# Second attention: the slot exponentials turned in one transpose, and the causal slot product as three blocks in two row tiles of PE

## The chip, the cores and the metric

The kernel runs on the 8 cores of one Trainium2 chip. Each core takes one of 8 independent sequences of 256 tokens by 256 features and runs the same program; there is no traffic between cores. The metric is the device time in microseconds of the slowest core. A core's engines are PE (TensorE, the matrix engine, with its weight loads shown as PEld), DVE (VectorE), ACT (ScalarE), POOL (GpSimd) and SP (SyncE, which issues the DMAs). Each runs its own instructions in program order and waits on semaphores for the others.

## The reference

Eight residual layers run one after the other. The change lies in the fifth, an attention with 16 heads, 128 wide, and 64 "slots" per head, here cut to what matters (T is 256, M is 64):

```python
q, k, v = heads(hs @ Wq.T), heads(hs @ Wk.T), heads(hs @ Wv.T)      # q, k turned by rope
s = clip(hs @ Ws1.T @ Ws2.T + bs2, -32, 32)                         # (T, M) of each head
es, enz = exp(s), exp(-cumlogsumexp(s, axis=tokens))
A = where(mask, einsum('td,jd->tj', q, k) * scale, 0)
ok = enz * einsum('tj,jm->tm', A, es)
qv = softmax(ok, axis=-1)
W2 = where(mask, einsum('tm,jm->tj', qv * enz, es), 0)              # contraction over 64 slots
o = einsum('tj,jd->td', W2, v)
out = (rmsnorm(o) * g_norm_weight * silu(hs @ Wg.T)) @ Wo.T
```

`mask` is lower triangular. In 128 by 128 blocks of (key, query), three of the four blocks of A and W2 hold anything: key block 0 with query blocks 0 and 1, and key block 1 with query block 1.

## The kernel before

`program` runs a load stage and eight layers; `l1_attention_block` is the fifth. In the profile it lasts from about 292 to 440 us of the span. The order on each engine is written out by hand, as one loop over a step `t` for each engine, in which the heads overlap: step `t` of PE makes the scores of head `t`, the W2 product of head `t-1`, the q and k projection of head `t+2`, the output of head `t-2`, and so on.

PE's step: `scores(t)`, `turn_o(t-2)`, `w2_products(t-1)`, `project_qk(t+2)`, `ok_products(t)`, `o_products(t-1)`, one half of `project_vg(t+1)`, in every fourth step `slots(...)` for the next four heads (called a slot step below: t = 2, 6 and 10), the other half of `project_vg`, `output(t-2)`, `slot_sums(t+1)`, `turn_es(t+1)`, `turn_w(t)`.

DVE's step: `take_sums` (the reciprocal that makes `enz`), the masked copy of A out of PSUM, the masked copy of W2 out of PSUM, `sum_qk(t+1)`, `cos_qk(t+2)`, `low_oT(t-2)`, `shift_ok(t)`, in slot steps `take_slots`, `mean_square(t-1)`, `slot_weights(t)` (it makes `slot_w`, which is qv * enz), `gate_o(t-1)` and `take_g(t+1)`.

ACT's step: `take_wT(t-1)`, `take_oT(t-2)`, the high parts of the weights of head `t+3`, `swap_qk(t+2)`, `square_o(t-1)`, `softmax(t)`, `take_v`, `tanh_g`, `high_wo`, `take_esT(t+1)`.

The parts that the change touches are these. The exponentials `es` of a head are 128 tokens by two token halves `j` by 64 slots. `turn_es` turns the halves one after the other, each into 64 partitions by 128 columns, so `esT` is 64 by 256, and ACT copies it (L1577). `turn_w` (L1460) does the same with `slot_w`, and ACT copies `wT` (L1592). `w2_products` contracts over the 64 partitions of `esT` and `wT` through the helper `causal_products` (L1431), which is also that of the scores: key block 0 against 256 query columns, key block 1 against 128. A product of plain f32 is recorded as two passes, each with a weight load; a transpose is one pass. DVE multiplies by the mask on the way out of PSUM in `masked` (L1750), once for A and once for W2. In the trace `a_w_bank` is the bank of W2 and of the turned `slot_w`, `a_w` (and on DVE `a_w<-`) the masked W2.

Of the kernel before, what the change touches and what calls it, by code (L numbers as in the profile page):

```python
# [15 lines left out]
F32 = mybir.dt.float32  # L16
BF16 = mybir.dt.bfloat16
F32R = mybir.dt.float32r
ALU = mybir.AluOpType
ACT = mybir.ActivationFunctionType  # L20
AX = mybir.AxisListType.X

P = 128
CORES = 8
S, D = 256, 256
KC = D // P
CT = S // P
LN_EPS = 1e-5
CAUSAL = S + P
# [151 lines left out]
def pe_residual(nc, sh, out):  # L181

    nc.tensor.matmul(out, sh.ident[:, :], sh.x[:, :, :], start=True, stop=False, skip_group_check=True)
# [42 lines left out]
def pe_normed_features(nc, sh, pe, banks, done, root=False):  # L226

    ready, count, src = (sh.rooted, sh.roots, sh.normal) if root else (sh.normed, sh.norms, sh.xn)
    for j in range(CT):
        pe.wait_ge(ready, CT * (count - 1) + j + 1)  # L230
        for kc in range(KC):
            last = nc.tensor.transpose(banks[kc][:, j * P:(j + 1) * P], src[:, j, kc * P:(kc + 1) * P], sh.ident[:, :])
            if j == CT - 1:
                last.then_inc(done, 1)
# [1059 lines left out]
def l1_attention_block(nc, sh, loads, following):  # L1294
# [8 lines left out]
    H, DH, M, R = A1_HEADS, 128, A1_SLOTS, A1_LOW  # L1303
# [5 lines left out]
    GROUP = 2 * S // (CT * M)  # L1309
# [9 lines left out]
    slot_done, slot_clipped, es_ready = s("slot_done"), s("slot_clipped"), s("es_ready")  # L1319
    esT_done, esT_ready = s("esT_done"), s("esT_ready")  # L1320
    sum_done, enz_ready = s("sum_done"), s("enz_ready")
    a_done, a_ready, ok_done, ok_read = s("a_done"), s("a_ready"), s("ok_done"), s("ok_read")
    shifted, exps_done, w_ready = s("shifted"), s("exps_done"), s("w_ready")
    wT_done, wT_ready, w2_done, w2_ready = s("wT_done"), s("wT_ready"), s("w2_done"), s("w2_ready")
# [5 lines left out]
    with ExitStack() as ctx:  # L1330
        sb = lambda name, shape, dt=F32: ctx.enter_context(nc.sbuf_tensor(f"a1_{name}", shape, dt))
        ps = lambda name: ctx.enter_context(nc.psum_tensor(f"a1_{name}_bank", [P, 2 * S], F32))
        w, ws1, ws2, rope, masks, gn = loads.w, loads.ws1, loads.ws2, loads.rope, loads.masks, loads.gn
# [7 lines left out]
        qk = sb("qk", [P, 2, 2, S])  # L1341
        v = sb("v", [P, 2, CT, DH])
        tanh = sb("tanh", [P, CT, DH])
        gate = sb("gate", [P, 2, CT, DH])
        slot_in, slot_es = sb("slot_in", [P, CT, GROUP * M]), sb("slot_es", [P, 2, CT, GROUP * M])
        es = lambda h: slot_es[:, h // GROUP % 2, :, h % GROUP * M:(h % GROUP + 1) * M]
        enz = sb("enz", [P, CT, M])
        esT = sb("esT", [M, 2, S])
        a = sb("a", [P, CAUSAL])
        ok, exps, slot_w = sb("ok", [P, CT, M]), sb("exps", [P, CT, M]), sb("slot_w", [P, CT, M])  # L1350
        top, total, inv = sb("top", [P, CT]), sb("total", [P, CT]), sb("inv", [P, CT])
        wT = sb("wT", [M, S])
        w2 = sb("w2", [P, CAUSAL])
        square = sb("square", [P, CT, DH])
        squares, ms, rms = sb("squares", [P, CT]), sb("ms", [P, CT]), sb("rms", [P, CT])
        og = sb("og", [P, CT, DH])
        oT_h, oT_l = (sb(f"oT_{n}", [P, S], F32R) for n in "hl")
        qk_bank, vg_bank, oT_bank, a_bank, w2_bank, o_bank, slot_bank, out_bank = (
            ps(n) for n in ("qk", "vg", "oT", "a", "w2", "o", "slot", "out"))
        vg = vg_bank[:, :].rearrange("p (j a e) -> p j a e", j=CT, a=2)  # L1360
        pair = qk_bank[:, :].rearrange("p (a t) -> p a t", a=2)
        slots3 = lambda bank: bank[:, 0:CT * M].rearrange("p (j m) -> p j m", j=CT)
        sumb, okb = slots3(slot_bank[:, S:2 * S]), slots3(slot_bank)
        slotb = slot_bank[:, :].rearrange("p (j m) -> p j m", j=CT)
        wTb, oTb, esTb = w2_bank[0:M, 0:S], oT_bank[:, 0:S], slot_bank[0:M, 0:S]
        out = out_bank[:, :].rearrange("p (j e) -> p j e", j=CT)
        block = sh.block

# [10 lines left out]
        def _(pe):  # L1379
# [42 lines left out]
                                 skip_group_check=True).then_inc(sum_done, 1)  # L1422

            def turn_es(h):
                for j in range(CT):
                    last = nc.tensor.transpose(esTb[:, j * P:(j + 1) * P], es(h)[:, j, :], sh.ident[:, :])
                last.then_inc(esT_done, 1)

            def causal_products(bank, keys, queries):
                for kb in range(CT):  # L1430
                    last = nc.tensor.matmul(bank[:, kb * S:kb * S + S - kb * P], keys[:, kb * P:(kb + 1) * P],  # L1431
                                            queries[:, kb * P:S], start=True, stop=True, skip_group_check=True)
                return last
# [21 lines left out]
            def turn_w(h):  # L1455
                pe.wait_ge(w_ready, h + 1)
                if h:
                    pe.wait_ge(w2_ready, h)
                for j in range(CT):
                    last = nc.tensor.transpose(wTb[:, j * P:(j + 1) * P], slot_w[:, j, :], sh.ident[:, :])  # L1460
                last.then_inc(wT_done, 1)

            def w2_products(h):
                pe.wait_ge(wT_ready, h + 1)
                causal_products(w2_bank, esT[:, h % 2, :], wT[:, :]).then_inc(w2_done, 1)

            def o_products(h):
                pe.wait_ge(w2_ready, h + 1)
# [26 lines left out]

            pe_normed_features(nc, sh, pe, (qk_bank, vg_bank), xT_banked)
            pe_residual(nc, sh, out)
            pe.wait_ge(x_low, KC)
            pe.wait_ge(xT_ready, KC)
            project_qk(0)  # L1500
            pe.wait_ge(*loads.ws1_in)
            for kc in range(KC):
                last = nc.tensor.matmul(o_bank[0:R, 0:S], ws1[:, kc, :], sh.xT[:, kc, :], start=kc == 0, stop=kc == KC - 1)
# [46 lines left out]
        def _(act):  # L1550
# [18 lines left out]
            def exp_slots(group):  # L1569
                act.wait_ge(slot_clipped, group + 1)  # L1570
                if group >= 2:
                    act.wait_ge(ok_done, (group - 1) * GROUP)
                nc.scalar.activation(slot_es[:, group % 2, :, :], slot_in[:, :, :], ACT.Exp).then_inc(es_ready, 1)

            def take_esT(h):
                act.wait_ge(esT_done, h + 1)
# [133 lines left out]
        def _(dve):  # L1710
# [5 lines left out]
            def cos_qk(h):  # L1716
                if h >= 2:
                    dve.wait_ge(qk_ready, h - 1)
                dve.wait_ge(qk_done, h + 1)
                nc.vector.tensor_tensor(cosed[:, h % 2, :, :], pair,  # L1720
                                        rope[:, 0, :].rearrange("p (a t) -> p a t", a=1).broadcast_to([P, 2, S]),
                                        ALU.mult).then_inc(qk_cosed, 1)

            def sum_qk(h):
                dve.wait_ge(qk_cosed, h + 1)
                dve.wait_ge(qk_sined, h + 1)
                nc.vector.tensor_tensor(qk[:, h % 2, :, :], cosed[:, h % 2, :, :], swapped[:, h % 2, :, :], ALU.add).then_inc(qk_ready, 1)
# [15 lines left out]
            def take_sums(h):  # L1743
                dve.wait_ge(sum_done, h + 1)
                dve.wait_ge(esT_ready, h + 1)
                nc.vector.reciprocal(enz[:, :, :], sumb).then_inc(enz_ready, 1)

            def masked(h, bank, dst, mask, done, ready):
                dve.wait_ge(done, h + 1)
                nc.vector.tensor_tensor(dst[:, :], bank[:, 0:CAUSAL], masks[:, mask, :], ALU.mult).then_inc(ready, 1)  # L1750

            def shift_ok(h):
                dve.wait_ge(ok_done, h + 1)
                dve.wait_ge(enz_ready, h + 1)
                nc.vector.tensor_tensor(ok[:, :, :], okb, enz[:, :, :], ALU.mult).then_inc(ok_read, 1)
                dve.wait_ge(ok_read, h + 1)
                chain.link(nc.vector.tensor_reduce(top[:, :], ok[:, :, :], AX, ALU.max))
                nc.vector.tensor_tensor(ok[:, :, :], ok[:, :, :], wide(top[:, :], M), ALU.subtract).then_inc(shifted, 1)
# [32 lines left out]
            def low_oT(h):  # L1791
                dve.wait_ge(oT_high, h + 1)
                nc.vector.scalar_tensor_tensor(out=oT_l[:, :], in0=oTb, scalar=gn_half[:, 0:1], in1=oT_h[:, :].bitcast(F32),
                                               op0=ALU.mult, op1=ALU.subtract).then_inc(oT_ready, 1)

            for t in range(H + 2):
                if t < H:
                    take_sums(t)
                    masked(t, a_bank, a, 0, a_done, a_ready)
                if 1 <= t <= H:  # L1800
                    masked(t - 1, w2_bank, w2, 1, w2_done, w2_ready)
                if t + 1 < H:
                    sum_qk(t + 1)
                if t + 2 < H:
                    cos_qk(t + 2)
                if t >= 2:
                    low_oT(t - 2)
                if t < H:
                    shift_ok(t)
                if (t + 2) % GROUP == 0 and t + 2 < H:  # L1810
                    take_slots((t + 2) // GROUP)
                if 1 <= t <= H:
                    mean_square(t - 1)
                if t < H:
                    slot_weights(t)
                if 1 <= t <= H:
                    gate_o(t - 1)
                if t + 1 < H:
                    take_g(t + 1)
# [624 lines left out]
```

## Time and profile before

| what | us |
|---|---|
| median of 3 runs (all: 726.32, 727.17, 739.42) | 727.17 |
| the profiled execution, device time | 725.84 |
| its span on the slowest core (core 7) | 724.1 |
| spans of the other cores | 717.2 to 723.4 |
| PE busy | 661.8 |
| DVE busy | 511.4 |
| ACT busy | 467.9 |
| POOL busy | 425.3 |

The device time of the profiled execution stands 1.7 us above its span. Busy times are sums over the whole program, in which eight layers with different limits follow each other; what a change in the fifth is worth has to be read from the 148 us of that layer. Start times in the rows are microseconds from the span's start, on core 7.

### The profile page before, as it was taken

Reading aid. Unit: us, or ns where it says so; the run is one execution under the profiler, and the core shown is the slowest. Engines: PE = TensorE matmul, PEld = TensorE weight load, DVE = VectorE, ACT = ScalarE, POOL = GpSimd, SP = SyncE. Lnnn points to the kernel's source line nnn. Section 1 sums busy time; section 2 is a strip of 40 time slices with the busy share of each in tenths; the row PEclk is TensorE's granted clock in tenths of the full one; section 3 lists DMA queues with packets and bytes.
Section 4 is the critical chain, followed back from the end, with each engine's and each line's share of the span. In section 5 each row is a group of like instructions: output and inputs, shape, how many; then the busy total and the mean of one; then the engine's idle time right before and its main releaser. Section 6 shows DMA issues by size and latency. Waiting matters only on the chain. (4 is left out here: it accounts for less than half of the span.)

```text
span 724.1 us, 12979 instructions; the slowest of 8 cores (717.2 to 724.1 us)
## 1 busy us (share of the span) xinstructions
PE 661.8 (91%) x4436; PEld 573.2 (79%) x4436; DVE 511.4 (71%) x1027; ACT 467.9 (65%) x1145; POOL 425.3 (59%) x321
## 2 busy tenths in 40 slices
PE   5899999998899999889999999995799999999898
PEld 4788869996668998679899977963688788788687
DVE  3787755555725555588888875449799999999544
ACT  3655446662227665556666636559899999999263
POOL 3444246762217663767676437700799899899483
PEclk9999999999999999999999999998799999999999
DMA  8334016671305557012233403714433333322050
GB/s 252 122 119 171 2 45 195 185 268 39 137 1 155 175 161 250 2 37 74 73 96 88 154 0 108 207 38 144 137 96 104 103 97 104 105 96 72 15 161 16
DMA packets 30868, 79.72 MB, mean 110 GB/s; under 512 B 4449, under 2 KB 5729, under 8 KB 30450
## 3 DMA queue, kind: packets, MB, share of 16 engines
q1 hardware_dynamic: 30802, 78.88, 35.5%
q8 instruction: 36, 0.59, 0.3%
q14 instruction: 30, 0.25, 0.1%
HBM read 78.47 MB, written 0.39 MB: 109 GB/s over the span
## 5 line engine op out<-in xcount | busy, mean ns | idle before, releaser
L2148 POOL TENSOR_TENSOR ss_hc<-ss_state,ss_crow 128x1024 f32<-128x1024 f32 x63 | 147.3, 2367 | 47.1 <-DMA ss_crow<-ss_c_rows 28.2
L215 POOL TENSOR_TENSOR f_w_l<-ffn_inputs,f_w_h 128x768 fp32r<-128x768 f32 x84 | 137.2, 1648 | 42.3 <-ACT f_w_h L755 42.3
L2233 DVE TENSOR_TENSOR_SCAN ss_state<-ss_decay,ss_dbu 128x1024 f32<-128x1024 f32 x64 | 141.9, 2268 | 4.4 <-PE ss_dbu L1987 4.2
L2012 PE MATMUL ss_y<-ss_hc,ident 128*128 128x256 f32 x512 | 119.6, 384 | 8.6 <-POOL ss_hc L2148 8.6
L2012 PEld LDWEIGHTS ss_y<-ss_hc,ident 128*128 128x128 f32 x512 | 95.1, 192 | 20.9 <-POOL ss_hc L2148 9.5
L2099 ACT ACTIVATE ss_decay<-ss_dt,ss_a_neg 128x256 f32<-128x256 f32 x256 | 106.4, 494 | 1.2 <-DVE ss_state L2233 1.2
L208 PE MATMUL f_gu<-f_x_h,f_w_h 128*128 128x256 f32 x336 | 97.4, 290 | 3.0 <-POOL f_w_l L215 2.1
L209 PE MATMUL f_gu<-f_x_l,f_w_h 128*128 128x256 f32 x336 | 95.0, 283 | 0.0
L210 PE MATMUL f_gu<-f_x_h,f_w_l 128*128 128x256 f32 x336 | 94.8, 282 | 0.0
L215 POOL TENSOR_TENSOR a_w_l<-attn_inputs,a_w_h 128x512 fp32r<-128x512 f32 x48 | 67.5, 1421 | 22.2 <-ACT a_w_h L1584 14.5
L755 ACT ACTIVATE f_w_h<-ffn_inputs 128x768 fp32r<-128x768 f32 x84 | 70.1, 844 | 1.2
L208 PEld LDWEIGHTS f_gu<-f_x_h,f_w_h 128*128 128x128 f32 x336 | 64.1, 191 | 5.8 <-POOL f_w_l L215 5.8
L2115 ACT ACTIVATE ss_scaled_u<-ss_uT,ss_bT 128x256 f32<-128x256 f32 x160 | 67.7, 493 | 1.4 <-PE ss_dbu L1987 1.4
L209 PEld LDWEIGHTS f_gu<-f_x_l,f_w_h 128*128 128x128 f32 x336 | 64.4, 192 | 0.0
L210 PEld LDWEIGHTS f_gu<-f_x_h,f_w_l 128*128 128x128 f32 x336 | 64.3, 191 | 0.0
L836 DVE TENSOR_TENSOR f_bcast<-f_act_g,f_bcast 128x256 f32<-128x256 f32 x66 | 28.2, 427 | 50.6 <-PE f_bcast L699 50.6
L761 ACT ACTIVATE f_act_g<-f_gu 128x256 f32<-128x256 f32 x84 | 32.3, 385 | 42.3 <-PE f_gu L210 42.3
L208 PE MATMUL f_out<-f_w_h,f_hidden_h 128*128 128x256 f32 x168 | 53.3, 317 | 2.2 <-DVE f_hidden_l L841 1.8
L1987 PE MATMUL ss_dbu<-ident,ss_scaled_u 128*128 128x128 f32 x320 | 42.7, 277 | 9.9 <-DVE ss_state L2233 9.4
L1987 PEld LDWEIGHTS ss_dbu<-ident,ss_scaled_u 128*128 128x128 f32 x320 | 36.1, 143 | 17.5 <-issue 13.0
L210 PE MATMUL f_out<-f_w_h,f_hidden_l 128*128 128x256 f32 x168 | 47.3, 282 | 0.0
L209 PE MATMUL f_out<-f_w_l,f_hidden_h 128*128 128x256 f32 x168 | 47.3, 282 | 0.0
(386 smaller groups left out, 1631.3 us busy)
## 6 DMA issues: line engine op xcount, KB each, us to landing
ffn_inputs<-in_f_w SPq DMA_DIRECT2D x84, 384.0 KB, 3.9
ss_crow<-ss_c_rows SPq DMA_DIRECT2D x64, 256.0 KB, 3.1
attn_inputs<-in_a_w SPq DMA_DIRECT2D x16, 640.0 KB, 4.7
attn_inputs<-in_a_w SPq DMA_DIRECT2D x16, 512.0 KB, 5.1
ffn_inputs<-in_f_hot SPq DMA_DIRECT2D x2, 704.0 KB, 9.9
attn_inputs<-in_rt_wqkvg SPq DMA_DIRECT2D x1, 1024.0 KB
attn_inputs<-in_rt_decay SPq DMA_DIRECT2D x1, 1024.0 KB, 9.9
attn_inputs<-in_rt_w_gate SPq DMA_DIRECT2D x1, 768.0 KB, 11.0
```

What stands on the lines that cost most here:

```text
L208: nc.tensor.matmul(bank, highs[0], highs[1], start=start, stop=False, **kw)
L209: nc.tensor.matmul(bank, highs[0], lows[1], start=False, stop=False, **kw)
L210: return nc.tensor.matmul(bank, lows[0], highs[1], start=False, stop=stop, **kw)
L215: return nc.gpsimd.tensor_tensor(low, value, high.bitcast(F32), ALU.subtract)
L755: nc.scalar.activation(w_h[:, t % SPLITS, :], w[:, t % RING, :], ACT.Copy).then_inc(w_high, 1)
L761: nc.scalar.activation(act_g[:, t % BANKS, :], gu[t % BANKS][:, 0, :], ACT.Silu).then_inc(silu_done, 1)
L1987: last = nc.tensor.transpose(dbu[k % SLOTS][:, i, kc, half * P:(half + 1) * P], scaled_u[:, turns(k) % 2, i, half, kc * P:(kc + 1) * P], s ...
L2012: last = nc.tensor.matmul(y[:, m, :], sh.ident[:, :], hc[:, k % DEEP, i, m, :], start=k == 0 and i == 0 and m == 0, stop=k == PAIRS - 1 an ...
L2099: last = nc.scalar.activation(decay[:, k % DEEP, i, m, :], dt[:, m, :], ACT.Exp, scale=a_neg[:, m, 2 * k + i:2 * k + i + 1])
L2115: last = nc.scalar.activation(scaled_u[:, turns(k) % 2, i, half, :], uT[:, half, :], ACT.Copy, scale=bT[:, half, 2 * k + i:2 * k + i + 1])
L2148: nc.gpsimd.tensor_tensor(hc[:, i, 0:n, :, :], state[:, i, 0:n, :, :], crow[:, k % CROWS, 0:n, :].rearrange("p (i a) t -> p i a t", a=1).b ...
L2233: nc.vector.tensor_tensor_scan(state[:, i, :, :, :].rearrange("p i k t -> p (i k t)"), decay[:, i, :, :, :].rearrange("p i k t -> p (i k t)"),
```

## The change

The transposed exponentials and weights now use all 128 partitions: token half 0 in partitions 0 to 63, half 1 in 64 to 127.

- The exponentials are stored with the two halves of a head next to each other, so `turn_es` is one transpose of 128 columns instead of two of 64, and `esT` is 128 by 128. ACT writes the exponentials in a strided order.
- `turn_w` turns both halves in one transpose into 128 partitions, and half 1 once more into partitions 0 to 63, since key block 0 needs the weights of both query halves. The copy `wT` is 128 by 256. One transpose of the identity, once for the whole layer, fills what would be unwritten in that area.
- `w2_products` is three matmuls of 128 columns over 64 partitions instead of one of 256 and one of 128. The second works on partitions 64 to 127, and it writes another PSUM bank, the upper half of that of `o`.
- DVE's masked copy of W2 reads its three blocks at a stride of 384 columns, across the two banks. The copy of A stays as it was.

```diff
-        slot_in, slot_es = sb("slot_in", [P, CT, GROUP * M]), sb("slot_es", [P, 2, CT, GROUP * M])
-        es = lambda h: slot_es[:, h // GROUP % 2, :, h % GROUP * M:(h % GROUP + 1) * M]
+        slot_in, slot_es = sb("slot_in", [P, CT, GROUP * M]), sb("slot_es", [P, 2, GROUP, CT, M])
+        es = lambda h: slot_es[:, h // GROUP % 2, h % GROUP, :, :]
-        esT = sb("esT", [M, 2, S])
+        esT = sb("esT", [CT * M, 2, P])
-        wT = sb("wT", [M, S])
+        wT = sb("wT", [CT * M, S])
+        w2_o_banks = ctx.enter_context(nc.psum_tensor("a1_w2_o_banks", [P, 4 * S], F32))
+        w2_bank, o_bank = w2_o_banks[:, 0:2 * S], w2_o_banks[:, 2 * S:4 * S]
+        w2_blocks = w2_o_banks[:, :].rearrange("p (b c) -> p b c", c=P)[:, 0:7:3, :]
-        wTb, oTb, esTb = w2_bank[0:M, 0:S], oT_bank[:, 0:S], slot_bank[0:M, 0:S]
+        wTb, oTb, esTb = w2_bank[:, 0:S], oT_bank[:, 0:S], slot_bank[:, 0:P]
+        rows = lambda kb: slice(kb * M, (kb + 1) * M)
...
             def turn_es(h):
-                for j in range(CT):
-                    last = nc.tensor.transpose(esTb[:, j * P:(j + 1) * P], es(h)[:, j, :], sh.ident[:, :])
-                last.then_inc(esT_done, 1)
+                nc.tensor.transpose(esTb, es(h).rearrange("p j m -> p (j m)"), sh.ident[:, :]).then_inc(esT_done, 1)
...
-                for j in range(CT):
-                    last = nc.tensor.transpose(wTb[:, j * P:(j + 1) * P], slot_w[:, j, :], sh.ident[:, :])
-                last.then_inc(wT_done, 1)
+                nc.tensor.transpose(wTb[:, 0:P], slot_w[:, :, :].rearrange("p j m -> p (j m)"), sh.ident[:, :])
+                nc.tensor.transpose(wTb[rows(0), P:S], slot_w[:, 1, :], sh.ident[:, :]).then_inc(wT_done, 1)
 
             def w2_products(h):
                 pe.wait_ge(wT_ready, h + 1)
-                causal_products(w2_bank, esT[:, h % 2, :], wT[:, :]).then_inc(w2_done, 1)
+                for block, kb, queries in ((0, 0, slice(0, P)), (2, 1, slice(0, P)), (1, 0, slice(P, S))):
+                    last = nc.tensor.matmul(w2_blocks[:, block, :], esT[rows(kb), h % 2, :], wT[rows(kb), queries],
+                                            start=True, stop=True, skip_group_check=True)
+                last.then_inc(w2_done, 1)
...
             pe_residual(nc, sh, out)
+            nc.tensor.transpose(wTb[:, P:S], sh.ident[:, :], sh.ident[:, :])
...
-                nc.scalar.activation(slot_es[:, group % 2, :, :], slot_in[:, :, :], ACT.Exp).then_inc(es_ready, 1)
+                nc.scalar.activation(slot_es[:, group % 2, :, :, :].rearrange("p h j m -> p j h m"),
+                                     slot_in[:, :, :].rearrange("p j (h m) -> p j h m", m=M), ACT.Exp).then_inc(es_ready, 1)
...
+            def masked_w2(h):
+
+                dve.wait_ge(w2_done, h + 1)
+                blocks = lambda t: t.rearrange("p (b c) -> p b c", c=P)
+                nc.vector.tensor_tensor(blocks(w2[:, :]), w2_blocks, blocks(masks[:, 1, :]), ALU.mult).then_inc(w2_ready, 1)
```

On PE, from the end of one step into the next, before the change (a row is a line, an instruction, what it writes and reads, its size, and how many; `a_slot_es` are the exponentials, `a_slot_w` the weights):

```order
L1421 MATMUL a_slot_bank<-a_slot_es,a_ones 128x64
L1426 MATMUL a_slot_bank<-ident,a_slot_es 64x128 x2
L1460 MATMUL a_w_bank<-ident,a_slot_w 64x128 x2
L1431 MATMUL a_a_bank<-a_qk 128x256
L1431 MATMUL a_a_bank<-a_qk 128x128
L1483 MATMUL a_oT_bank<-ident,a_og 128x128 x2
L1431 MATMUL a_w_bank<-a_wT,a_esT 128x256
L1431 MATMUL a_w_bank<-a_wT,a_esT 128x128
```

The same place on PE with the change:

```order
L1424 MATMUL a_slot_bank<-a_slot_es,a_ones 128x64
L1428 MATMUL a_slot_bank<-ident,a_slot_es 128x128
L1460 MATMUL a_w_o_banks<-ident,a_slot_w 128x128
L1461 MATMUL a_w_o_banks<-ident,a_slot_w 64x128
L1432 MATMUL a_a_bank<-a_qk 128x256
L1432 MATMUL a_a_bank<-a_qk 128x128
L1486 MATMUL a_oT_bank<-ident,a_og 128x128 x2
L1466 MATMUL a_w_o_banks<-a_wT,a_esT 128x128 x3
```

Nothing has moved; one transpose is gone, and the W2 product is three pieces instead of two. The orders on DVE, ACT, POOL and SP are as before, with other shapes at `esT` (128 by 128), `wT` (128 by 256) and the strided reads and writes.

## Rows read from the trace of the kernel before

**Rows 1.** Busy time in a stretch of the layer: PE, PEld, DVE, ACT, POOL; clock, DMA.

```profile
360.00:380.00 20.00, 19.68 (x151) 17.96 (x148) 17.87 (x40) 12.63 (x36) 14.01 (x14) 1.00 0.28 84
```

**Rows 2.** Who waited for whom, 310 to 430 us: total us, times, longest.

```profile
PEld a_w_bank L1460 <- DVE a_slot_w L1765: 8.0, 12, 2.3
DVE a_ms L1769 <- ACT a_square L1599: 7.7, 11, 1.1
DVE a_slot_in L1741 <- PE a_slot_bank L1408: 2.5, 3, 0.8
PEld a_w_bank L1431 <- issue: 2.3, 14, 0.2
```

**Rows 3.** DVE in order of time, one step: start, duration, what.

```profile
362.61 1.58 DVE L1727 TENSOR_TENSOR a_qk<-a_cosed,a_swapped 128x512 f32<-128x512 f32 x1
364.11 0.68 DVE L1720 TENSOR_TENSOR a_cosed<-a_qk_bank,attn_inputs 128x512 f32<-128x512 f32 x1
...
366.71 0.17 DVE L1769 TENSOR_SCALAR a_ms<-a_squares 128x2 f32<-128x2 f32 x1 [0.69 <-ACT a_square L1599]
...
367.83 0.60 DVE L1776 SCALAR_TENSOR_TENSOR a_og<-a_o_bank,a_rms,a_gate 128x128 f32<-128x128 f32 x2
368.54 0.42 DVE L1734 SCALAR_TENSOR_TENSOR a_gate<-a_tanh,a_vg_bank 128x256 f32<-128x256 f32 x1
368.88 0.95 DVE L1746 RECIPROCAL a_enz<-a_slot_bank 128x128 f32<-128x128 f32 x1
369.75 0.49 DVE L1750 TENSOR_TENSOR a_a<-a_a_bank,attn_inputs 128x384 f32<-128x384 f32 x1
370.16 0.55 DVE L1750 TENSOR_TENSOR a_w<-a_w_bank,attn_inputs 128x384 f32<-128x384 f32 x1
370.62 1.56 DVE L1727 TENSOR_TENSOR a_qk<-a_cosed,a_swapped 128x512 f32<-128x512 f32 x1
...
374.71 0.17 DVE L1769 TENSOR_SCALAR a_ms<-a_squares 128x2 f32<-128x2 f32 x1 [0.69 <-ACT a_square L1599]
```

**Rows 4.** ACT in order of time, the same step.

```profile
364.82 0.60 ACT L1557 ACTIVATE a_swapped<-a_qk_bank 64x512 f32<-64x512 f32 x1 [2.02 <-DVE a_cosed L1720]
...
366.57 0.31 ACT L1588 ACTIVATE a_exps<-a_ok 128x128 f32<-128x128 f32 x1
...
367.84 0.38 ACT L1577 ACTIVATE a_esT<-a_slot_bank 64x256 f32<-64x256 f32 x1
```

**Rows 5.** PE in order of time, the same step; x6 is six passes.

```profile
363.57 0.78 PE L1451 MATMUL a_slot_bank<-a_slot_es,a_a 128*128 128x64 f32 x6
364.18 0.89 PE L1474 MATMUL a_o_bank<-a_v,a_w 128*128 128x128 f32 x6
...
367.43 0.38 PE L1426 MATMUL a_slot_bank<-ident,a_slot_es 128*64 128x128 f32 x2
367.96 0.41 PE L1460 MATMUL a_w_bank<-ident,a_slot_w 128*64 128x128 f32 x2 [0.16 <-DVE a_slot_w L1765]
368.21 0.82 PE L1431 MATMUL a_a_bank<-a_qk 128*128 128x256 f32 x4
368.86 0.38 PE L1483 MATMUL a_oT_bank<-ident,a_og 128*128 128x128 f32 x2
369.17 0.92 PE L1431 MATMUL a_w_bank<-a_wT,a_esT 64*128 64x256 f32 x4
370.02 0.39 PE L208 MATMUL a_qk_bank<-a_x_h,a_w_h 128*128 128x256 f32 x1
```

**Rows 6.** DVE, the step behind a slot step (t = 7).

```profile
361.55 0.50 DVE L1750 TENSOR_TENSOR a_a<-a_a_bank,attn_inputs 128x384 f32<-128x384 f32 x1
362.13 0.56 DVE L1750 TENSOR_TENSOR a_w<-a_w_bank,attn_inputs 128x384 f32<-128x384 f32 x1
```

**Rows 7.** DVE in the last steps (t = 15 and 16).

```profile
423.78 0.96 DVE L1746 RECIPROCAL a_enz<-a_slot_bank 128x128 f32<-128x128 f32 x1 [0.19 <-ACT a_esT L1577]
...
430.60 0.56 DVE L1750 TENSOR_TENSOR a_w<-a_w_bank,attn_inputs 128x384 f32<-128x384 f32 x1 [1.38 <-PE a_w_bank L1431]
```

More of the change, by code:

```diff
@@ L1357, in l1_attention_block @@
         oT_h, oT_l = (sb(f"oT_{n}", [P, S], F32R) for n in "hl")
-        qk_bank, vg_bank, oT_bank, a_bank, w2_bank, o_bank, slot_bank, out_bank = (
-            ps(n) for n in ("qk", "vg", "oT", "a", "w2", "o", "slot", "out"))
+        qk_bank, vg_bank, a_bank, oT_bank, slot_bank, out_bank = (ps(n) for n in ("qk", "vg", "a", "oT", "slot", "out"))
+        w2_o_banks = ctx.enter_context(nc.psum_tensor("a1_w2_o_banks", [P, 4 * S], F32))
+        w2_bank, o_bank = w2_o_banks[:, 0:2 * S], w2_o_banks[:, 2 * S:4 * S]
+        w2_blocks = w2_o_banks[:, :].rearrange("p (b c) -> p b c", c=P)[:, 0:7:3, :]
         vg = vg_bank[:, :].rearrange("p (j a e) -> p j a e", j=CT, a=2)
@@ L1746, in take_sums, with masked_a @@
                 nc.vector.reciprocal(enz[:, :, :], sumb).then_inc(enz_ready, 1)
-            def masked(h, bank, dst, mask, done, ready):
-                dve.wait_ge(done, h + 1)
-                nc.vector.tensor_tensor(dst[:, :], bank[:, 0:CAUSAL], masks[:, mask, :], ALU.mult).then_inc(ready, 1)
+            def masked_a(h):
+                dve.wait_ge(a_done, h + 1)
+                nc.vector.tensor_tensor(a[:, :], a_bank[:, 0:CAUSAL], masks[:, 0, :], ALU.mult).then_inc(a_ready, 1)
+            def masked_w2(h):
+                dve.wait_ge(w2_done, h + 1)
+                blocks = lambda t: t.rearrange("p (b c) -> p b c", c=P)
+                nc.vector.tensor_tensor(blocks(w2[:, :]), w2_blocks, blocks(masks[:, 1, :]), ALU.mult).then_inc(w2_ready, 1)
             def shift_ok(h):
@@ L1798, in _ @@
                     take_sums(t)
-                    masked(t, a_bank, a, 0, a_done, a_ready)
+                    masked_a(t)
                 if 1 <= t <= H:
-                    masked(t - 1, w2_bank, w2, 1, w2_done, w2_ready)
+                    masked_w2(t - 1)
                 if t + 1 < H:
```

## The prediction

> **What bounds the kernel now.** The totals of the page name PE as the busiest engine, but they mix eight layers, so I read the layer that is changed alone. First the busy times in a stretch [rows 1]: PE 19.68 of 20 us, DVE 17.87. That looks like a layer bound by PE, in which every pass saved would count. The list of waits says otherwise [rows 2]: PE's weight loads wait 12 times, 8.0 us in all, for DVE's `slot_w` ahead of `turn_w`. An engine that bounds a loop doesn't wait in it, so somebody else sets the pace, and PE is only nearly as slow.
>
> To find who, I follow one step in order of time, from DVE's `ms` at 366.71 to the next at 374.71, a step of 8.00 us [rows 3]. After `ms` DVE runs without a gap into `enz` at 368.88 (2.17 us later), A at 369.75 (0.87), W2 at 370.16 (0.41), `sum_qk` at 370.62 (0.46); from there to `cos_qk` it takes 1.50 (362.61 to 364.11, the same place one step earlier). ACT has been idle for 2.02 us for that product, and starts its swap 0.71 later, at 364.82 [rows 4]. From there it goes without a gap through swap, squares and the exponential, and `ms` starts 1.89 after it, where DVE has waited 0.69 us. The pieces are 2.17 + 0.87 + 0.41 + 0.46 + 1.50 + 0.71 + 1.89 = 8.01: the whole step is **a ring of DVE and ACT with no PE in it**. PE in this step ends `turn_es` early and waits for `slot_w` (turn_w begins at 367.96) [rows 5]. That it does so in step after step is in the 11 waits of `ms` for the squares [rows 2].
>
> How close is PE? Its W2 product starts at 369.17 and its modelled end is 0.92 later, 370.09; DVE takes W2 at 370.16 [rows 3, 5]. A comes 0.41 before that, and a copy of A is recorded as 0.49 long, so DVE hardly waited: a W2 product that came later by over 0.07 us would enter the ring.
>
> I count the 16 heads thus: steps 3, 4, 5, 7, 8, 9, 11 and 12 are such rings; steps 2, 6 and 10 are slot steps; step 13 and those behind it form the tail, steps 0 and 1 the start.
>
> **The change part by part.** *`turn_es`*, one transpose less: the scores take 0.65 us for their four passes (368.21 to 368.86), 768 columns together, so a pass of 128 columns takes 0.11 [rows 5]. In the eight rings it lies directly ahead of the wait for `slot_w`, so that wait grows by 0.11 and nothing else changes.
>
> *`turn_w`*: still two passes. The first now loads 128 columns instead of 64. `turn_o`, with 128, is recorded as 0.38 for two, the same as `turn_es` with 64 [rows 5]: I count nothing.
>
> *`w2_products`*: before, four passes (two of 256 columns, two of 128), 0.85 us from 369.17 to 370.02. The scores, with the same columns over 128 partitions, take those 0.65 [rows 5]. So 0.20 goes to entering and leaving the shape of 64 partitions; the 14 short gaps called issue, 2.3 us in all, are its visible part [rows 2]. This 0.20 stays, as the new product has that shape too. What is new is six passes of 128 columns. If they follow one another, at 0.11 each, they take 0.66 and with the 0.20 it is 0.86: nothing gained. If the two passes of partitions 64 to 127 run wholly beside the others, four count, 0.44 + 0.20 = 0.64, a gain of 0.21. Which? The six passes of `ok_products` have only 64 columns, and yet take 364.18 - 363.57 = 0.61 us, 0.10 each, about as long as passes of 128 columns [rows 5]. A pass with its load seems to cost 0.10 whatever its columns, and the new product has six loads instead of four. That speaks for little overlap. I take 0.10, between the ends of 0 and 0.21, nearer to the row of `ok_products` than to the full claim.
>
> The Trainium skill, "TensorEngine Tiling (Array Packing)", Key Properties, says that different tiles can execute both weight loads and matmuls in parallel, and that a change of the tiling mode, but not of the tile, drains the engine. The trace agrees with the drain as far as it goes (the 0.20 above); no row here shows two tiles side by side. By that rule the gain would be the 0.21 of the second case, and the sum that of the first rival.
>
> *Copies on ACT*: `esT` goes from 64 by 256 (0.38) to 128 by 128, for which `exps` has 0.31 [rows 4], 0.07 less. I take 0.10 at most, hidden in the rings by the 2.02 of idle ACT. `wT` keeps its 256 columns. The strided write of the exponentials stands in three slot steps and once in the start; I count nothing.
>
> *DVE's masked W2*: this one is **in the ring**, so what it gains or costs counts in nearly all 16 heads. It is the same 384 elements. The nearest rows are A (0.49) and W2 itself (0.55) [rows 3], so from -0.05 to 0, and if three pieces across two banks cost as little again, +0.05. Over 16 heads that is -0.8 to +0.8 us, value 0. How far could it go? Two pieces as two instructions (`og`, 0.60) against one of the same size (`gate`, 0.42) cost 0.18 more [rows 3]; three pieces can hardly cost more than 2 x 0.18 = 0.36.
>
> *The sum*, with 0.10 for the product:
> - Eight ring steps: 0. PE's gain becomes a longer wait of PE for `slot_w`. The cover is the ring of DVE and ACT.
> - Three slot steps. Here DVE waits up to 0.8 us for PE's `slots`, 2.5 in all [rows 2], so PE is on the path, and the product ahead of it gives its 0.10. In the step behind, DVE takes W2 0.58 after A instead of 0.41 [rows 3, 6]: 0.17 of waiting for PE, which the 0.11 of `turn_es` and the 0.10 of the product remove. 3 x (0.10 + 0.17) = 0.8.
> - Start: the first `esT` is waited for, 0.10, and step 1 waits for W2, 0.10. Together 0.2.
> - Tail: step 13 waits for PE once, 0.10; step 15 waits 0.19 for `esT` [rows 7], which the shorter transpose and copy remove, and has the same 0.17 as above; step 16 waits 1.38 for W2 [rows 7], of which the product gives 0.10. Together 0.56.
> - Added transpose of the identity: 0.11 on PE, once, while it waits for the first low parts: 0.
>
> The sum is 0.8 + 0.2 + 0.56 = 1.6 us. With a product gain of 0 it is 3 x 0.11 + 0.1 + 0.3 = 0.7; with 0.21 it is 3 x 0.38 + 0.3 + 0.8 = 2.2. The later layers start when this one ends, and the tail feeds them directly, so it is carried over whole. Against the profiled execution, 725.84, that gives 724.2. The median of the runs, 727.17, stands 1.3 above that execution and the lowest run, 726.32, stands 0.5 above it; taking 1.0, about their middle, the forecast is **725.2 us**.
>
> **The rivals.** *Full overlap*: the product falls by 0.21 and the sum is 2.2, so 724.6. For it speaks that the tiles read other partitions and write other banks, against it the 0.10 per pass of `ok_products`. It differs little, since the rings swallow it.
>
> *PE bound after all*: every PE saving counts, 16 x (0.11 + 0.10) = 3.4 us, or 16 x 0.32 = 5.1 with full overlap, giving 721.7 to 723.4. For it speaks PE's busy share, against it the 8.0 us of waiting.
>
> *Slower: each switch between the row tiles drains PE.* The product goes from partitions 0 to 63 to 64 to 127 and back, two switches. If each costs what entering and leaving the shape costs now, 0.20, the product is 0.86 + 0.40 = 1.26, which is 0.41 more. DVE has 0.07 of room, so 0.34 enters the ring in the 8 ring steps and the full 0.41 in the others: about 16 x 0.36 = 5.8 more, less the 0.7 of the other parts: 731.3. It turns from gain to loss once the product grows by some 0.1 us. Against it: nothing drains where one weight is followed by the next in the same shape.
>
> *Slower: the strided masked copy*: 0.36 x 16 = 5.8, less 1.6, so 730.4; zero gain at 0.10 per head.
>
> *It doesn't do what it says*: the three matmuls follow one another, 0.7 gained, 726.1. That is the lower end of the forecast's own range.
>
> **How the numbers follow.** Forecast and its near ends (0.7 to 2.2): 0.62, of which the serial case has some 0.2; full overlap: 0.15; PE bound: 0.08; tile switches: 0.08; strided copy: 0.07. Times of the same kernel here scatter by about 1 us. The forecast's own range with that is 723.5 to 727.2. To leave out no more than 2 in 10, the range reaches down over the PE-bound case and part of the way up to the slower ones: 722.4 to 728.8. A measurement of this kernel tells about 2%, 14.5 us, from no change; no case reaches that, so faster 0.01, same 0.97, slower 0.02.
>
> **What the profile would show.** In the ring steps: a distance of `ms` to `ms` of still 8.00, with PE's gap ahead of `turn_w` longer by 0.2. The W2 product from its first pass to the next projection: 0.75 (0.64 full overlap, 0.86 none, over 1.2 with drains). DVE's masked W2: 0.55. The slot wait of DVE: from 0.8 to about 0.7. The forecast is wrong if the ring step itself changes, which would be by the masked copy, or by W2 arriving after 370.16 of this step; or by `sum_qk`, 1.58 us here, coming to lie beside other work.

## The result and the profile after

The ratio of the changed kernel to the one before is **0.9966, 95% interval 0.9951 to 0.9982**: faster by 2.5 us (1.3 to 3.6), within 2%. The times compared are 723.73, 724.05, 724.16 and 725.11 us, 724.1 in the middle; the forecast was 725.2 us. Executions in which cores had a lower granted clock are left out of the comparison, and since the profiled one (735.65 us) is such a one on cores 6 and 7, all rows from here on are of **core 5**, whose clock in this layer is 1.00 in both kernels.

There the layer, from the start of DVE's first `x_l` to that of its last statistics of the output, went from 143.88 to 142.43 us: 1.45 less. The profile shows no more; the other 1.0 us of the 2.5 lies inside the interval and has no place in the rows. (The layer begins at 289.82 on this core before and at 292.87 after, a scatter from earlier layers, which the change does not touch.)

PE in one ring step of the changed kernel, the place of [rows 5]:

```profile
341.47 0.28 PE L1428 MATMUL a_slot_bank<-ident,a_slot_es 128*128 128x128 f32 x1
342.24 0.33 PE L1460 MATMUL a_w_o_banks<-ident,a_slot_w 128*128 128x128 f32 x1 [0.49 <-DVE a_slot_w L1776]
342.40 0.27 PE L1461 MATMUL a_w_o_banks<-ident,a_slot_w 128*64 128x128 f32 x1
342.51 0.82 PE L1432 MATMUL a_a_bank<-a_qk 128*128 128x256 f32 x4
343.17 0.38 PE L1486 MATMUL a_oT_bank<-ident,a_og 128*128 128x128 f32 x2
343.48 0.71 PE L1466 MATMUL a_w_o_banks<-a_wT,a_esT 64*128 64x128 f32 x6
344.12 0.39 PE L208 MATMUL a_qk_bank<-a_x_h,a_w_h 128*128 128x256 f32 x1
```

The W2 product takes 344.12 - 343.48 = 0.64 us instead of 0.85, and its six passes end 0.71 after the start where four ended at 0.92. `turn_es` is one transpose. PE's wait for `slot_w` has grown from 0.16 to 0.49. From `turn_w` to the scores it is 0.27 instead of 0.25.

DVE, ACT and POOL in the same step, for [rows 3] and [rows 4]:

```profile
340.98 0.17 DVE L1780 TENSOR_SCALAR a_ms<-a_squares 128x2 f32<-128x2 f32 x1 [0.68 <-ACT a_square L1604]
...
344.43 0.55 DVE L1761 TENSOR_TENSOR a_w<-a_w_o_banks,attn_inputs 128x384 f32<-128x384 f32 x1
344.89 1.60 DVE L1732 TENSOR_TENSOR a_qk<-a_cosed,a_swapped 128x512 f32<-128x512 f32 x1
...
349.01 0.17 DVE L1780 TENSOR_SCALAR a_ms<-a_squares 128x2 f32<-128x2 f32 x1 [0.68 <-ACT a_square L1604]
```

```profile
341.88 0.29 ACT L1582 ACTIVATE a_esT<-a_slot_bank 128x128 f32<-128x128 f32 x1
...
343.59 0.47 ACT L1612 ACTIVATE a_oT_h<-a_oT_bank,a_gn_half 128x256 fp32r<-128x256 f32 x1 [0.49 <-PE a_oT_bank L1486]
343.96 0.62 ACT L1589 ACTIVATE a_w_h<-attn_inputs 128x512 fp32r<-128x512 f32 x1
```

```profile
344.66 2.97 POOL L215 TENSOR_TENSOR a_w_l<-attn_inputs,a_w_h 128x512 fp32r<-128x512 f32 x2 [0.85 <-ACT a_w_h L1589]
```

The strided masked copy still takes 0.55 and `esT` 0.29 instead of 0.38. The step, `ms` to `ms`, is 8.03 us: 0.03 *longer* than before. And `sum_qk` is 1.60 instead of 1.58. Those two small differences are what the rest of this study follows.

The waits of the layer, 305 to 425 us, for [rows 2]:

```profile
PEld a_w_o_banks L1460 <- DVE a_slot_w L1776: 8.9, 11, 2.4
DVE a_ms L1780 <- ACT a_square L1604: 7.2, 10, 1.1
PEld a_w_o_banks L1466 <- issue: 2.3, 14, 0.2
DVE a_slot_in L1746 <- PE a_slot_bank L1411: 1.8, 3, 0.6
```

DVE waits 1.8 instead of 2.5 us for PE in the three slot steps, and the gaps called issue ahead of the product are unchanged: 14 times, 2.3 us.

Distances from one `ms` to the next on core 5, in us, which add up the layer:

| ending in step | before | after | change in all |
|---|---|---|---|
| 2, 6, 10 (slot) | 8.76, 8.75, 8.75 | 8.58, 8.58, 8.57 | -0.53 |
| 3, 7, 11 (behind) | 8.13, 8.14, 8.12 | 8.04, 8.03, 8.04 | -0.28 |
| 4, 5, 8, 9, 12 (ring) | 8.00 | 8.03 | +0.14 |
| 13, 14, 15, 16 | 7.73, 5.89, 6.29, 5.48 | 7.54, 5.89, 6.08, 5.29 | -0.59 |
| start, up to the first `ms` | 23.67 | 23.47 | -0.20 |

### The profile page after: what moved, and what is told of

Same layout as the page of the kernel before. It is cut to its first block and busy times, and to the rows that moved or that the text cites. A ratio compares the mean times of both kernels' runs of the same rounds, so it can differ in the third digit from the quotient of the medians.

```text
span 733.9 us, 13013 instructions; the slowest of 8 cores (719.3 to 733.9 us)
## 1 busy us (share of the span) xinstructions
PE 674.3 (92%) x4453; PEld 584.7 (80%) x4453; DVE 513.1 (70%) x1027; ACT 467.0 (64%) x1145; POOL 424.9 (58%) x321
## 5 line engine op out<-in xcount | busy, mean ns | idle before, releaser
L208 PE MATMUL f_gu<-f_x_h,f_w_h 128*128 128x256 f32 x336 | 99.7, 297 | 2.7 <-POOL f_w_l L215 2.0
L209 PE MATMUL f_gu<-f_x_l,f_w_h 128*128 128x256 f32 x336 | 97.4, 290 | 0.0
L210 PE MATMUL f_gu<-f_x_h,f_w_l 128*128 128x256 f32 x336 | 97.2, 289 | 0.0
L208 PEld LDWEIGHTS f_gu<-f_x_h,f_w_h 128*128 128x128 f32 x336 | 67.4, 201 | 5.3 <-POOL f_w_l L215 5.1
L209 PEld LDWEIGHTS f_gu<-f_x_l,f_w_h 128*128 128x128 f32 x336 | 67.6, 201 | 0.0
L210 PEld LDWEIGHTS f_gu<-f_x_h,f_w_l 128*128 128x128 f32 x336 | 67.5, 201 | 0.0
L208 PE MATMUL f_out<-f_w_h,f_hidden_h 128*128 128x256 f32 x168 | 54.8, 326 | 1.7 <-DVE f_hidden_l L841 1.3
```

The lines of the kernel that those rows point to most:

```text
L208: nc.tensor.matmul(bank, highs[0], highs[1], start=start, stop=False, **kw)
L209: nc.tensor.matmul(bank, highs[0], lows[1], start=False, stop=False, **kw)
L210: return nc.tensor.matmul(bank, lows[0], highs[1], start=False, stop=stop, **kw)
```

## What holds `sum_qk`

The step behind a slot step gives the clue. There DVE had waited 0.17 us for W2 [rows 6]. It no longer does, but `sum_qk`, which follows, has become longer by just that. Before, DVE and POOL:

```profile
326.28 1.58 DVE L1727 TENSOR_TENSOR a_qk<-a_cosed,a_swapped 128x512 f32<-128x512 f32 x1
```

```profile
326.02 1.29 POOL L215 TENSOR_TENSOR a_w_l<-attn_inputs,a_w_h 128x512 fp32r<-128x512 f32 x1 [1.08 <-ACT a_w_h L1584]
```

After:

```profile
328.69 1.75 DVE L1732 TENSOR_TENSOR a_qk<-a_cosed,a_swapped 128x512 f32<-128x512 f32 x1
```

```profile
328.60 2.98 POOL L215 TENSOR_TENSOR a_w_l<-attn_inputs,a_w_h 128x512 fp32r<-128x512 f32 x2 [0.99 <-ACT a_w_h L1589]
```

Take the end of `sum_qk` less the start of POOL's first subtraction of weights: 327.86 - 326.02 = 1.84 and 330.44 - 328.60 = 1.84. It is 1.82 to 1.85 in all 26 steps of both kernels that have such a subtraction, whenever `sum_qk` itself started; in the last two steps that have a `sum_qk`, where POOL has no subtraction, it takes 0.68. One of these, before the change:

```profile
408.05 0.68 DVE L1727 TENSOR_TENSOR a_qk<-a_cosed,a_swapped 128x512 f32<-128x512 f32 x1
```

So not DVE but POOL sets where `sum_qk` ends. POOL's subtraction waits for ACT's high parts; these stand behind `take_oT`, which waits for PE's `turn_o`; and ahead of `turn_o` PE has the scores and `turn_w`. **The ring does run through PE**: `slot_w`, `turn_w`, scores, `turn_o`, `take_oT`, `high`, POOL, the end of `sum_qk`, `cos_qk`, swap, squares, exponential, `slot_w`. The prediction's theory (A) was a ring of DVE and ACT alone; the new one (B) is this.

## The experiments

**Extra work on PE ahead of `turn_o`.**

```diff
+                for _ in range(2):
+                    nc.tensor.transpose(oT_bank[:, S:S + P], sh.ident[:, :], sh.ident[:, :])
                 for j in range(CT):
                     last = nc.tensor.transpose(oTb[:, j * P:(j + 1) * P], og[:, j, :], sh.ident[:, :])
```

> The changed kernel with two more transposes of the identity on PE, 0.22 us together, between the scores and turn_o of each step from t = 2 on; nothing reads them. Theory A (the prediction's): a step is a ring of DVE and ACT with no PE in it, and PE waits 0.49 us for slot_w ahead of turn_w in each ring step, so the two are swallowed and the step stays at 8.03 us. Theory B (formed from the changed kernel's trace): DVE's sum_qk always ends 1.82 to 1.85 us after POOL has begun the first low part of the weights, however early sum_qk starts, and that POOL work hangs on PE by turn_w, scores, turn_o, take_oT and high on ACT. Then PE's stretch from turn_w to turn_o is in the ring, and the step grows by all of the 0.22, to 8.25 us, with sum_qk at about 1.8 us.

A ring step became 8.24 to 8.26 us, with PE's wait for `slot_w` of 0.46 still there. `sum_qk` took 1.81:

```profile
342.47 0.17 DVE L1782 TENSOR_SCALAR a_ms<-a_squares 128x2 f32<-128x2 f32 x1 [0.68 <-ACT a_square L1606]
...
346.40 1.81 DVE L1734 TENSOR_TENSOR a_qk<-a_cosed,a_swapped 128x512 f32<-128x512 f32 x1
...
350.73 0.17 DVE L1782 TENSOR_SCALAR a_ms<-a_squares 128x2 f32<-128x2 f32 x1 [0.68 <-ACT a_square L1606]
```

```profile
343.73 0.33 PE L1460 MATMUL a_w_o_banks<-ident,a_slot_w 128*128 128x128 f32 x1 [0.46 <-DVE a_slot_w L1778]
```

PE waits in every step, and yet the added 0.22 us count in full: theory A is refuted. A wait of PE at one place says nothing about the passes behind it.

**`turn_o` ahead of the scores.** The calls `turn_o(t - 2)` and `scores(t)` are exchanged in PE's loop.

> The changed kernel with turn_o of head t-2 ahead of the scores of head t on PE. The transposes of o then begin as soon as gate_o is done, about 0.4 us earlier. Theory A: no part of the ring is touched, the step stays at 8.03 us and the time is that of the changed kernel; if the scores come late for DVE, it is slower. Theory B: ACT's high parts and POOL's low parts begin about 0.4 us earlier, sum_qk ends as much earlier (about 1.2 us long), and the step falls to about 7.65 us; over the 8 ring steps some 3 us less, with the slot steps gaining little.

`sum_qk` fell to 1.14, as B said:

```profile
344.16 1.14 DVE L1732 TENSOR_TENSOR a_qk<-a_cosed,a_swapped 128x512 f32<-128x512 f32 x1
345.38 0.69 DVE L1725 TENSOR_TENSOR a_cosed<-a_qk_bank,attn_inputs 128x512 f32<-128x512 f32 x1
```

The step fell only to 7.84, not 7.65. The scores, the product and with them the projection now stand behind a wait for `og` (4.2 us in 13 times), and `cos_qk`, which reads the projection, starts only at 345.38, 0.08 after `sum_qk` is done. The slot steps grew to 8.89. The ratio to before was 0.9971 (0.9946 to 0.9997), no better than that of the change, 0.9966. B's mechanism held and its size was missed, since the next bound was not counted.

**ACT's high parts first**, on the changed kernel:

```diff
-                if t >= 2:
-                    take_oT(t - 2)
                 if t + 3 < H:
                     high(t + 3, 0)
                     high(t + 3, 1)
+                if t >= 2:
+                    take_oT(t - 2)
```

> The changed kernel with ACT making the high parts of the weights of head t+3 ahead of take_oT of head t-2, so that they no longer wait for PE's turn_o. Theory A: the high parts have slack and the ring does not hold them, step 8.03 us, no change. Theory B: POOL begins its low part 0.8 us earlier, sum_qk falls from 1.60 to about 0.8 us, the ring of DVE, ACT and POOL would take some 7.25 us, and PE, which loses its wait of 0.49 us for slot_w, sets the step at about 7.55 us. Over the 8 ring steps 3.9 us less than the changed kernel, about 720 us.

```profile
339.41 0.17 DVE L1780 TENSOR_SCALAR a_ms<-a_squares 128x2 f32<-128x2 f32 x1 [0.67 <-ACT a_square L1604]
...
343.32 0.72 DVE L1732 TENSOR_TENSOR a_qk<-a_cosed,a_swapped 128x512 f32<-128x512 f32 x1
...
346.95 0.17 DVE L1780 TENSOR_SCALAR a_ms<-a_squares 128x2 f32<-128x2 f32 x1 [0.67 <-ACT a_square L1604]
```

Step 7.54, `sum_qk` 0.72, ratio to before 0.9928 (0.9911 to 0.9945), around 721.3 us. The size is what B said, from an edit that moves three lines on an engine that is idle for 2 us of each step [rows 4]. The reason given for the 7.55, that PE would then be full, was wrong: PE's loads still wait for `slot_w`, 12 times and 6.1 us in all, and the next run shows what holds the step instead.

**The same order without the change:**

> The same change of ACT's order made to the kernel before, without the new transposes and the new product. Theory A: no change, step 8.00 us. Theory B: the step falls until PE sets it, 8.00 less PE's wait of about 0.32 us, so 7.7 us, some 2.6 us less over the 8 ring steps than the kernel before. The difference of this kernel to the one with the change and the same order is then what the change is worth where PE sets the step: 0.11 of turn_es and 0.21 of the W2 product less 0.02 of turn_w, 0.30 us a step, some 4 us over the layer, more than twice what it brought with the old order (1.45 us in the layer on an undisturbed core).

Step 7.72, ratio 0.9970 (0.9955 to 0.9984), around 724.4 us. The change is worth 0.18 us a ring step here, not 0.30. DVE's `cos_qk` now waits for the projection, 12 times and 6.0 us in all:

```profile
342.96 0.69 DVE L1720 TENSOR_TENSOR a_cosed<-a_qk_bank,attn_inputs 128x512 f32<-128x512 f32 x1 [0.51 <-PE a_qk_bank L210]
```

So a third ring, over `turn_w`, scores, `turn_o`, W2 product, projection and `cos_qk`, had become the longest. The product's 0.21 lies in it, less the 0.03 of `turn_w`; the 0.11 of `turn_es`, ahead of the wait for `slot_w`, does not. From the first `ms` to the last, the layer differs by 2.75 us (113.88 and 111.13), against 1.26 in the old order (116.04 and 114.78).

**The order of the three matmuls:**

```diff
-                for block, kb, queries in ((0, 0, slice(0, P)), (2, 1, slice(0, P)), (1, 0, slice(P, S))):
+                for block, kb, queries in ((0, 0, slice(0, P)), (1, 0, slice(P, S)), (2, 1, slice(0, P))):
```

> The changed kernel with the three matmuls of the W2 product in another order: both of partitions 0 to 63 first, that of partitions 64 to 127 last. Theory side by side: passes of different partitions overlap and passes of the same ones follow at 0.11 us. In the order as changed that makes the 0.64 us from the first pass to the next projection; with both of 0 to 63 first, four passes follow one another, and only the first of the other two overlaps, so 0.75 us. Theory narrow passes: the six passes are just cheaper each, whatever partitions they use, and the order makes no difference, 0.64. In the ring of the changed kernel the product has no part, so the step stays at 8.03 us by either.

The same 0.64:

```profile
350.15 0.71 PE L1466 MATMUL a_w_o_banks<-a_wT,a_esT 64*128 64x128 f32 x6
350.79 0.39 PE L208 MATMUL a_qk_bank<-a_x_h,a_w_h 128*128 128x256 f32 x1
```

The expectation that a pass only overlaps with its neighbours in the order of the program failed, and this run alone leaves open whether the second row tile matters at all. The next one answers it.

**All three in one row tile** (key block 1 then uses the exponentials and weights of token half 0, so the layer computes something else with the same sizes):

```diff
-                    last = nc.tensor.matmul(w2_blocks[:, block, :], esT[rows(kb), h % 2, :], wT[rows(kb), queries],
+                    last = nc.tensor.matmul(w2_blocks[:, block, :], esT[rows(0), h % 2, :], wT[rows(0), queries],
```

> The changed kernel with all three matmuls of the W2 product on partitions 0 to 63: key block 1 takes the exponentials and weights of token half 0, so this part of the computation is another one; sizes, banks and counts are those of the change. The run with the exchanged order took the same 0.64 us as the change, so the order does not matter, but it did not tell whether the second row tile does. Theory side by side: without a second tile the six passes follow one another, 0.21 + 5 x 0.11 + 0.09 = 0.85 us from the first pass to the next projection. Theory narrow passes: three matmuls of 128 columns take 0.64 us wherever they stand.

```profile
343.43 0.93 PE L1466 MATMUL a_w_o_banks<-a_wT,a_esT 64*128 64x128 f32 x6
344.30 0.38 PE L208 MATMUL a_qk_bank<-a_x_h,a_w_h 128*128 128x256 f32 x1
```

0.87 us: without the second row tile the three matmuls cost as much as the two of before. **Running side by side is real and is worth 0.23 us**, two whole passes of the six. The slot waits went back to 0.83 to 0.85, and the steps 13 and 16 to 7.75 and 5.52, near the 7.73 and 5.48 of before. The Trainium skill, "TensorEngine Tiling (Array Packing)", Key Properties, says that different tiles can load and multiply in parallel; these runs agree, with 0.64 against 0.87.

How the passes lie inside the 0.64 can be read from the same traces, by asking how many of the six have begun 0.2 us after the first. In the order of the change, in the exchanged order, and in one row tile:

```profile
343.48 0.38 PE L1466 MATMUL a_w_o_banks<-a_wT,a_esT 64*128 64x128 f32 x2
350.15 0.39 PE L1466 MATMUL a_w_o_banks<-a_wT,a_esT 64*128 64x128 f32 x2
343.43 0.37 PE L1466 MATMUL a_w_o_banks<-a_wT,a_esT 64*128 64x128 f32 x1
```

Two passes of one tile do not begin that close together, as the last row shows. So in the exchanged order one of the two is a pass of partitions 64 to 127, which stands third in the program: PE begins it beside the first matmul and ahead of the second. That is why the order made no difference.

**`turn_w`'s two transposes exchanged**, the one with 64 columns of weights first:

> The changed kernel with turn_w's two transposes exchanged: the one with the load of 64 columns first, the one with 128 second. Theory: the 0.03 us by which a ring step grew (8.00 to 8.03) is the load of 128 columns that stands open behind PE's wait for slot_w, carried by turn_o, ACT and POOL to the end of sum_qk; with the short load first it is gone, step 8.00 to 8.01, and turn_w to the scores 0.25 instead of 0.27. Rival: the 0.03 comes from DVE's strided read or another copy, and stays, 8.03.

```profile
355.37 0.17 DVE L1780 TENSOR_SCALAR a_ms<-a_squares 128x2 f32<-128x2 f32 x1 [0.68 <-ACT a_square L1604]
...
363.39 0.17 DVE L1780 TENSOR_SCALAR a_ms<-a_squares 128x2 f32<-128x2 f32 x1 [0.68 <-ACT a_square L1604]
```

Ring steps of 8.01 (8.02 in the two rows), `sum_qk` 1.57 to 1.58, and 0.24 from `turn_w` to the scores. So the 0.03 was in the main the longer load, which nothing hides behind a wait. This run and the next two are read by their steps alone, where the granted clock is 1.00.

**POOL's subtraction in two halves:**

```diff
-                pool_low(nc, w[:, h % RING, cols], w_h[:, h % SPLIT, cols], w_l[:, h % SPLIT, cols]).then_inc(w_low, 1)
+                for c in (slice(cols.start, cols.start + D), slice(cols.start + D, cols.stop)):
+                    last = pool_low(nc, w[:, h % RING, c], w_h[:, h % SPLIT, c], w_l[:, h % SPLIT, c])
+                last.then_inc(w_low, 1)
```

> The changed kernel with POOL's subtraction of 512 columns (the low parts of the weights) issued as two of 256. In the changed kernel sum_qk ends 1.83 to 1.85 us after the first subtraction begins and 0.58 to 0.61 after the second does, wherever it starts itself. Theory turn by turn: sum_qk, which reads two tiles of SBUF, stands still until the POOL instruction that is under way has ended, and then runs its 0.6 us. With halves its turn comes after some 0.62 us and it ends 1.2 to 1.3 after the start of the first, so it is about 1.0 us long and a ring step falls to PE's limit, about 7.5 us. Theory shared: both engines just go slower side by side until POOL's work is done, and halves change nothing, sum_qk 1.6 us and the step 8.03 us.

```profile
346.38 1.06 DVE L1734 TENSOR_TENSOR a_qk<-a_cosed,a_swapped 128x512 f32<-128x512 f32 x1
```

```profile
346.15 0.74 POOL L215 TENSOR_TENSOR a_w_l<-attn_inputs,a_w_h 128x256 fp32r<-128x256 f32 x1 [0.85 <-ACT a_w_h L1589]
```

`sum_qk` ends 347.44 - 346.15 = 1.29 after POOL's start instead of 1.84, and a ring step is 7.54 us. The same amount of POOL work, started 0.23 us ahead of `sum_qk` as in the changed kernel, costs DVE 0.55 us less because it comes in smaller pieces. The two take turns by whole instructions. POOL pays as well: in the changed kernel its second subtraction, which begins while `sum_qk` runs, is recorded as 1.72 us and the first as 1.28.

**`turn_o` behind the projection**, with ACT's high parts first and `turn_w`'s transposes exchanged. The W2 product writes into the bank that `gate_o` reads, and `turn_o`, which waits for `gate_o`, no longer stands ahead of it, so it gets a wait of its own:

```diff
                 pe.wait_ge(wT_ready, h + 1)
+                if h:
+                    pe.wait_ge(og_ready, h)
...
                 if t < H:
                     scores(t)
-                if t >= 2:
-                    turn_o(t - 2)
...
                 if t + 2 < H:
                     project_qk(t + 2)
+                if t >= 2:
+                    turn_o(t - 2)
```

> The changed kernel with ACT's high parts first (as in the earlier run), turn_w's transposes exchanged, and turn_o moved behind the projection of q and k, so that between slot_w and the projection only turn_w, the scores and the W2 product stand. Theory ring: the step of 7.54 us was set by that stretch of PE with cos_qk, swap, squares and slot_w behind it, so up to 0.25 goes, 7.3 us. Theory full engine: PE's own passes with the exposed load fill some 7.5 us of a step, so it stays within 0.05 of 7.5, and the time within 0.5 us of that run.

7.33 to 7.35 us: a fall of 0.20, as the theory of a ring says. PE now has no wait left in these steps: `turn_w` follows `turn_es` at once. So the last two runs ask what the change is worth when PE itself is full.

> The kernel before, without the change, in the order of the earlier run with turn_o behind: ACT's high parts first and turn_o behind the projection of q and k. There PE had no wait left in a step of 7.34 us, so here PE's own passes should set the step: 7.34 and what the change saves on PE, 0.11 for turn_es and 0.21 for the W2 product, 7.66 us. By the rival, that the ring still sets it, it is 7.34 and the 0.21 alone, as turn_es does not stand in the ring: 7.55 us. Time: some 2.6 us above the kernel with the change in this order over the 8 ring steps, and about 1.5 more for the others.

> The same kernel as the earlier run with turn_o behind (all three edits on the changed kernel), once more, for its time beside the one without the change and on a less disturbed chip. Step 7.34 us. Against the run with ACT's high parts first alone (7.54, ratio 0.9928) 8 x 0.2 us less: ratio about 0.990 to the kernel before, some 719.5 us.

Without the change 7.64, with it 7.35:

```profile
337.27 0.17 DVE L1769 TENSOR_SCALAR a_ms<-a_squares 128x2 f32<-128x2 f32 x1 [0.62 <-ACT a_square L1599]
...
344.90 0.17 DVE L1769 TENSOR_SCALAR a_ms<-a_squares 128x2 f32<-128x2 f32 x1 [0.62 <-ACT a_square L1599]
```

```profile
336.52 0.17 DVE L1782 TENSOR_SCALAR a_ms<-a_squares 128x2 f32<-128x2 f32 x1 [0.62 <-ACT a_square L1606]
...
343.86 0.17 DVE L1782 TENSOR_SCALAR a_ms<-a_squares 128x2 f32<-128x2 f32 x1 [0.62 <-ACT a_square L1606]
```

That is 0.29 a step, nearly all that PE saves (0.11 + 0.21 - 0.02), and 3.6 us from the first `ms` to the last (113.12 and 109.50). The 7.64 is what was expected of a full PE (7.66), not of the ring (7.55). The ratios to before are 0.9951 (0.9925 to 0.9976) and **0.9910 (0.9876 to 0.9944)**; the times stand around 723.5 and 720.4 us. The last is the fastest version found, by the layer and among the times compared.

| ring step, us | without the change | with it |
|---|---|---|
| order as it was | 8.00 | 8.03 |
| ACT's high parts first | 7.72 | 7.54 |
| and `turn_o` behind the projection | 7.64 | 7.35 |

## Why the prediction came out right, and where it was not

*What bounds the step.* Wrong in a way that matters. That PE waits, and that PE's saving would only lengthen that wait, was right (0.16 to 0.49). "A ring of DVE and ACT with no PE in it" was not: I took the 1.50 us from `sum_qk` to `cos_qk` as DVE's own time, though of the 1.58 in [rows 3] only 0.68 is its work. The rest is a turn taken by POOL, which the list of waits does not show. The run with extra work ahead of `turn_o` settles it. That the pieces added up to 8.01 proved nothing: start times that follow one another around a step of 8.00 add up to it whatever holds each of them. The prediction named a ring step that changes as the sign that it was wrong, and the step did change, by 0.03.

*Eight ring steps, 0.* That the savings came to 0 there was forecast for the wrong reason, and so in part luck: `turn_es` stands ahead of PE's wait and the W2 product behind `turn_o`, and what stands between the two counts in full. A cost came as well: `turn_w`'s 128-column load, which I had counted at nothing, 0.03 a step, 0.14 us in the five pure ring steps.

*The W2 product, 0.10.* Mis-sized. It gained 0.21, the far end, with real overlap of the two row tiles. The row of `ok_products`, from which I argued for little overlap, has all its passes on 128 partitions and says nothing of loads into different tiles. The rival of full overlap was the true case for the product: two of the six passes run wholly beside others.

*Slot steps and those behind, 0.27 each, 0.8 in all.* Measured 0.81, with the parts differing: 0.18 in the slot step instead of 0.10 (the product's 0.21, less the 0.03) and 0.09 in the step behind instead of 0.17, where the 0.17 us of waiting did vanish and went into `sum_qk` (1.58 to 1.75) behind POOL. That the total fits is luck.

*Start 0.2, tail 0.56.* Measured 0.20 and 0.59; steps 13 and 16 gave 0.19 each instead of 0.10, step 15 gave 0.21 instead of 0.36. In step 15 DVE came through W2 0.33 earlier, nearly as counted, but `shift_ok`, which waits for PE's `ok_products`, gave 0.11 of it back.

*Masked copy, 0.* 0.55 before and after. Reading three blocks from two banks costs nothing that the rows show.

*The sum, 1.6 us.* On core 5 it was 1.45, in the whole kernel 2.5 (1.3 to 3.6). It is near because two misses cancel: twice the gain on the product, and a ring that gives a part back. With the product at its true 0.21 the same working gives 2.2. The 0.8 between is 0.14 in the ring steps, 0.33 in the slot steps and those behind them, and 0.31 in start and tail. The time, 725.2, came out 1.1 above the 724.1 measured. It also had 1.0 us laid on the profiled execution, where the times compared before the change stand around 726.3, 0.5 above it.

*The slower rivals* did not come: a switch between row tiles costs nothing that shows (0.64 with it, 0.87 in one tile), and the copy kept its time. Their prices were reckoned from a base 0.6 too low; from the forecast's own, 725.84 + 1.0, they are 731.9 and 731.0. "PE bound after all" was false for this order and true for the last one.

## What to carry to other kernels

When a step of a pipeline seems to close over two engines, check that each duration in it is the operation's own: the same instruction at 0.68 in one place and 1.58 in another is a wait that no list of waits shows, and its releaser is whatever starts the other engine. A saving on an engine that waits elsewhere in the loop is worth nothing or its full size, depending on whether it lies on the stretch from the wait to the work that others hang on; adding a known dummy cost on that stretch tells in one run. Here the order on an idle engine was worth more (0.49 us a step) than the passes saved, and it made the saved passes count.

## What the runs showed of the hardware

- DVE's sum of two SBUF tiles (128 by 512) and POOL's subtraction take turns by instruction: beside a POOL instruction of 512 columns the sum ended 1.82 to 1.85 us after that one's start, whether it was begun 0.03 us after it (extra work on PE) or 1.12 after it (high parts first); beside instructions of 256 columns it ended 1.28 to 1.29 after the first. Alone it takes 0.68. The whole hold is recorded as busy time. DVE's `cos_qk`, which reads one operand from PSUM, kept its time beside the same POOL work (0.68, and 0.69 without it).
- Three matmuls over 64 partitions by 128 columns in plain f32, two in one row tile and one in the other, took 0.64 us to the next instruction, in either order tried, against 0.87 in one tile. Two passes of the free tile ran beside others, and when their matmul stood third in the program PE began it ahead of the second.
- An exposed weight load counts: with 128 columns ahead of the first pass behind a wait, 0.27 us for two transposes; with 64, 0.24 to 0.25.
